# Decoder layer on one core: the key, value and query biases move from TensorE matmuls to VectorE adds, the query's behind the maximum and subtraction of the scores

## The chip, the cores and the metric

The kernel runs on one core of a Trainium2 chip. The metric is the device time of one launch in microseconds (us). Five engines work side by side, each through its own list of instructions in order, and meet only at semaphores: TensorE (PE in the profile, its weight loads PEld), VectorE (DVE), ScalarE (ACT), GpSimd (POOL), and SyncE (SP), which issues transfers.

## The reference

A decoder layer over 64 sequences of 64 tokens with 256 features (4096 tokens): three parts, each added to the residual. The first is self-attention without a softmax, with products of two learned maps for queries and keys and a norm for each head. The second is the cross-attention that the change touches. The third is a routed feed-forward part: 32 experts, 4 for each token, and a shared expert.

```python
x1 = x + self_attention(layernorm(x))
q = layernorm(x1) @ Wq.T + bq        # [tokens, 16 heads, 16]
k = ctx @ Wk.T + bk
v = ctx @ Wv.T + bv
att = softmax(scores(q, k)) @ v      # scores: head against head of one token
x2 = x1 + att @ Wo.T + bo
out = x2 + moe(rmsnorm(layernorm(x2)))   # top 4 of 32 experts, and a shared one
```

In the kernel the softmax of cross-attention runs, for each token, over its 16 heads, so queries and keys of a token meet in small 32x32 matmuls, four beside each other.

## The kernel before

The tokens are cut into 32 tiles of 128. The first two thirds of the launch are a software pipeline over these tiles, written out by hand: 39 steps, of which the first 10 (`HEAD`) and the last 7 are unrolled and 22 run as a hardware loop, two steps a turn. In step n, stage A0 works on tile n, A1 on tile n-1, A2 on n-2, B on n-3, T1 on n-4, T2 on n-5, C1 on n-6 and C2 on n-7. `st.on(B)` says that the step has a tile at that stage. `st.wait("kv_ps", B)` waits until the semaphore of that name has counted the tile at stage B. Within a step each engine does its share in the order in which its `step` function is written; nothing reorders it. The last third of the launch runs the experts and sums their rows; the change does not touch it.

What the change and the steps of the prediction touch, by tile names and lines of the kernel before:

- PE makes key and value of a tile in the PSUM bank TA (128x512). `bias` (line 526) writes the bias there by a matmul of the identity with the bias rows `b_x`, and `project` (line 530) adds two products with the context `c_t`; `kv_ps` then counts. The query is made the same way in S[:, 1], 128x256, by line 526 and line 530 with W_q; `Q_ps` counts. A matmul in fp32 shows as two records on PE.
- The output projection (line 530 with W_o) has a bias matmul too; that one stays.
- ACT copies key and value out of TA at the start of the next step (lines 790 and 763, `kv_cp`), and the query out of S just before the exponential of the scores (line 763, then line 852). Both go to the buffers k_p, v_p and q_p, which lie in the tile the profile calls w. DVE then transposes them (lines 978, 985, 1014).
- DVE takes the scores of a tile out of the bank KK: maximum over the keys (line 1118), subtraction of it (line 1121, output soft). ACT takes the exponential (line 852), and behind it in its order copies hT, the transposed normalised rows (line 763), for which PE waits at line 660 to make gate and up products and the router's logits. ACT's line 865 (eg) follows, and DVE waits for eg at line 1127 (top), its last piece of work in a step.
- The normalised row x1n for the query goes from DVE's statistics (lines 973 and 982, mv_b) over four small operations of ACT (r_b) to x1n (line 776); PE turns it (line 521, TB<-x1n), and behind that in PE's order stands the output projection, whose result DVE adds in line 1023.

The lines that wait and copy before the change, on ACT:

```python
st.wait("kv_ps", B)
st.wait("kt_ok", B + 2)
nc.scalar.copy(k_p[:, st.par(B), :, 0:DK], kv_heads(TA[:, 0:D]))
st.wait("vt_ok", B + 2)
copy(v_p[:, st.par(B), :, 0:DK], kv_heads(TA[:, D:2 * D]), "kv_cp")
```

Of the kernel before, what the change touches and what calls it, by code (L numbers as in the profile page):

```python
# [24 lines left out]
ALU = mybir.AluOpType  # L25
# [5 lines left out]
D = 256  # L31
H = 16
DK = D // H
KC = D // P
# [10 lines left out]

def decoder_layer_kernel(nc, a, out):
    NB, _, _ = a["x"].shape
    T = NB * L
    NT = T // P
# [21 lines left out]
    with ExitStack() as ctx:  # L71
        def sb(name, shape, dt=F32):
            return ctx.enter_context(nc.sbuf_tensor(name, shape, dt))

        def ps(name, shape, dt=F32):
            return ctx.enter_context(nc.psum_tensor(name, shape, dt))

        def sem(name):
            return ctx.enter_context(nc.semaphore(name))


        ident = sb("ident", [P, P])
# [19 lines left out]
        W_q = sb("W_q", [P, KC, D])  # L102
        W_o = sb("W_o", [P, KC, D])
        b_x = sb("b_x", [P, 4, D])
# [8 lines left out]
        lent = w2[:].rearrange("p e d -> p (e d)")  # L113
# [3 lines left out]
        prod = lent[:, 4096:8192].rearrange("p (n c) -> p n c", n=4)  # L117
# [23 lines left out]
        x1T = sb("x1T", [P, KC, P])  # L141
        c_t = sb("c_t", [P, 2, KC, P])
        q_p = prod[:, 0, :].rearrange("p (b h i) -> p b h i", b=2, h=H)
        k_p = prod[:, 1, :].rearrange("p (b h i) -> p b h i", b=2, h=H)
        v_p = prod[:, 2, :].rearrange("p (b h i) -> p b h i", b=2, h=H)
        q_t = prod[:, 3, 0:512].rearrange("p (c h t) -> p c h t", h=H, t=2)
        k_t = prod[:, 3, 512:1024].rearrange("p (c h t) -> p c h t", h=H, t=2)
        v_t = sb("v_t", [P, NP, H, 2])
# [99 lines left out]
        TA = ps("TA", [P, 512])  # L248
# [3 lines left out]
        S = ps("S", [P, 4, 512])  # L252
# [15 lines left out]
        s = {n: sem(n) for n in names}  # L268
# [58 lines left out]
        A0, A1, A2, B, T1, T2, C1, C2 = range(8)  # L327
# [30 lines left out]
        def token_tiles(eng, step):  # L358
# [3 lines left out]
            with eng.Fori(1, NT // 4) as turn:  # L362
                for q in range(4):
                    step(Step(eng, turn, q, 4))

        def gate(eng, tick):

            eng.sem_inc(tick, 1)
# [7 lines left out]
        def _(sp):  # L376
# [87 lines left out]
            def feed(st):  # L464
                if not st.fixed or st.n + 4 < MT:
                    sp.wait_ge(s["gx_ps"], st.done(0))
                    gate(sp, s["tick"])
                    load_rows(st.n + 4, st.q % 4)
# [31 lines left out]
        def _(pe):  # L500
            mm = nc.tensor.matmul
# [4 lines left out]
            for n in range(4):  # L506
                if n >= 2:
                    pe.wait_ge(s["fold_done"], n - 1)
                bank = S[:, n % 2, :].rearrange("p (k d) -> p k d", k=KC)
# [11 lines left out]
                    last = nc.tensor.transpose(bank[:, k * P:(k + 1) * P], src[:, k * P:(k + 1) * P], ident[:])  # L521
                last.then_inc(s[done], 1)

            def bias(bank, b):

                mm(bank, ident[:], b, start=True, stop=False)  # L526

            def project(bank, lhs, w, done, biased=False):
                for k in range(KC):
                    last = mm(bank, lhs[:, k, :], w[:, k], start=(k == 0 and not biased), stop=(k == KC - 1))  # L530
                last.then_inc(s[done], 1)

            def step(st):
                if st.on(A1):
                    st.wait("xT_ok", A1)
                    for n, bank, done in ((0, QQ, "q_ps"), (2, KK, "k_ps")):
# [3 lines left out]
                        for f in range(2):  # L540
                            for c in range(KC):
                                for k in range(KC):
                                    last = mm(bank[:, (f * KC + c) * P:(f * KC + c + 1) * P],  # L543
                                              w_f[:, n + f, k, c * P:(c + 1) * P], xT[:, k, :],
                                              start=(k == 0), stop=(k == KC - 1))
# [13 lines left out]
                    flip(TB, x1n, "x1T_ps")  # L559
                if st.on(C1):  # L560
                    st.wait("s_ok", A2)
                    bias(S[:, 2, 0:D], b_x[:, 3, :])
                    st.wait("attT_ok", C1)
                    project(S[:, 2, 0:D], attT, W_o, "Wo_ps", biased=True)
                if st.on(A2):
# [12 lines left out]
                if st.on(T2):  # L578
# [6 lines left out]
                    for c in range(NP):  # L585
                        for j in range(4):
                            r = slice(PADW * j, PADW * (j + 1))
                            last = mm(QQ[r, c * PADW:(c + 1) * PADW], v_s[r, st.par(T2), c, :], pr_t[r, c, :],  # L588
                                      start=True, stop=True)
                    last.then_inc(s["av_ps"], 1)  # L590
                if st.on(A1):
# [9 lines left out]
                    for b in range(2):  # L601
                        for c in range(KC):
                            for j in range(4):
# [3 lines left out]
                                          start=True, stop=True)  # L607
# [14 lines left out]
                if st.on(A2):  # L622
                    st.wait("kv_cp", B)
                    st.wait("v_ok", A1)
                    bias(TA[:], b_x[:, 1:3, :].rearrange("p n d -> p (n d)"))
                    pe.wait_ge(c_in[st.par(A2)], st.dma(A2))
                    project(TA[:], c_t[:, st.par(A2)], lent[:, 2048:3072].rearrange("p (k d) -> p k d", k=KC), "kv_ps", biased=True)
                if st.on(C1):
                    st.wait("h_ok", C1)
                    st.wait("acc_ok", C2)  # L630
# [3 lines left out]
                if st.on(B):  # L634
                    st.wait("attT_ok", C1)
                    st.wait("s_ok", A1)
                    bias(S[:, 1, 0:D], b_x[:, 0, :])
                    st.wait("x1T_ok", B)
                    project(S[:, 1, 0:D], x1T, W_q, "Q_ps", biased=True)
                if st.on(A0):  # L640
                    st.wait("xn_ok", A0)
                    st.wait("qf_ok", A1)
# [13 lines left out]
                if st.on(C1):  # L656
                    st.wait("hT_ok", C1)
                    for f in range(2):
                        for k in range(KC):
                            mm(TB[:, f * P:(f + 1) * P], w_sgu[:, k, f, :], hT[:, k, :],  # L660
                               start=(k == 0), stop=(k == KC - 1))
                    project(TB[:, D:D + E], hT, w_gate, "gu_ps")
                if st.on(A1):

                    st.wait("osq_ok", A1)
                    mm(S[:, 0, D:2 * D], headmask[:], osq[:], start=True, stop=True).then_inc(s["ms_ps"], 1)

            pipeline(pe, step)


# [71 lines left out]
        def _(act):  # L742
# [10 lines left out]
            def clear(first, last):  # L753
                for f in range(first, last):
                    act.dma_start(fill[f], zeros[:].rearrange("p (o d) -> p o d", o=1).to_broadcast([P, E * CAP // P // FILLS, D])  # L755
                                  ).then_inc(z_in, 16)
# [5 lines left out]
            def copy(dst_, src, done):  # L762
                nc.scalar.copy(dst_, src).then_inc(s[done], 1)  # L763
# [7 lines left out]
            def normal(dst_, src, mv, r, st, which, stage):  # L771

                st.wait(f"r_{which}_ok", stage)
                A_(r[:, 0:1], r[:, 2:3], ACT.Identity, scale=r[:, 1:2]).then_inc(s[f"nb_{which}_ok"], 1)
                st.wait(f"nb_{which}_ok", stage)
                A_(dst_[:], src, ACT.Identity, scale=r[:, 1:2], bias=r[:, 0:1]).then_inc(s["xn_ok" if which == "a" else "x1n_ok"], 1)
# [1 line left out]
            def tiles(bank):  # L778
                return bank.rearrange("p (k t) -> p k t", t=P)

            def kv_heads(bank):
                return bank.rearrange("p (h d) -> p h d", h=H)

            def step(st):
                if st.fixed and st.n < 3:
                    clear(2 + 2 * st.n, 4 + 2 * st.n)
                if st.on(B):
                    st.wait("kv_ps", B)
                    st.wait("kt_ok", B + 2)
                    nc.scalar.copy(k_p[:, st.par(B), :, 0:DK], kv_heads(TA[:, 0:D]))  # L790
                    st.wait("vt_ok", B + 2)
                    copy(v_p[:, st.par(B), :, 0:DK], kv_heads(TA[:, D:2 * D]), "kv_cp")
                if st.on(B):
                    st.wait("mv_b_ok", B)
                    A_(r_b[:, 2:3], mv_b[:, 0:1], ACT.Identity, scale=-1.0)
# [44 lines left out]
                if st.on(A0):  # L840
# [1 line left out]
                    A_(r_a[:, 2:3], mv_a[:, 0:1], ACT.Identity, scale=-1.0)  # L842
                    rsqrt((r_a[:, 0:1], r_a[:, 1:2]), mv_a[:, 1:2], eps[:, 0:1], 1.0, st, "ln_a_ok", "r_a_ok", A0)
                    normal(xn, x_t[:, st.par(A0), :], mv_a, r_a, st, "a", A0)
                if st.on(B):
                    st.wait("Q_ps", B)
                    st.wait("qt_ok", B + 2)
                    copy(q_p[:, st.par(B), :, 0:DK], kv_heads(S[:, 1, 0:D]), "Q_cp")
                if st.on(T1):
                    st.wait("scm_ok", T1)  # L850
                    st.wait("prt_ok", T1 + 1)
# [18 lines left out]
                if st.on(A1):  # L870
                    st.wait("ms_ps", A1)
                    rsqrt((osq[:], r_o[:]), S[:, 0, D:2 * D], eps[:, 0:1], 1.0 / DK, st, "ln_o_ok", "r_o_ok", A1)

            pipeline(act, step)


# [33 lines left out]
        def _(v):  # L910
            tt = nc.vector.tensor_tensor
# [49 lines left out]
            v.wait_ge(s["w_in"], 16 * 11)  # L961

            def step(st):
                if st.on(T2):

                    st.wait("pr_ok", T2)
                    st.wait("av_ps", T2 + 1)
                    nc.vector.transpose(pr_t[:].rearrange("p c i -> p (c i)"), pr.rearrange("p c i -> p (c i)")
                                        ).then_inc(s["prt_ok"], 1)
# [144 lines left out]
                if st.on(T1):  # L1114

                    st.wait("sc_ps", T1)
                    kk = KK[:].rearrange("p (c i) -> p c i", i=PADW)
                    nc.vector.tensor_reduce(mx[:], kk, X, ALU.max).then_inc(s["mx_ok"], 1)
                    st.wait("mx_ok", T1)
                    st.wait("pr_ok", T1 + 1)  # L1120
                    tt(scm, kk, mx[:].rearrange("p (c o) -> p c o", o=1).to_broadcast([P, NP, PADW]), ALU.subtract
                       ).then_inc(s["scm_ok"], 1)
                if st.on(C1):

                    st.wait("eg_ok", C1)
                    gate(v, s["tick"])
                    nc.vector.max(top[:], TB[:, D:D + E]).then_inc(s["top_ok"], 1)  # L1127
                    st.wait("top_ok", C1)
                    gate(v, s["tick"])
                    nc.vector.max_index(topi[:], top[:], TB[:, D:D + E]).then_inc(s["topi_ok"], 1)  # L1130
                    ts(dl[:], top[:, 0:TOPK], top[:, 0:1], None, ALU.subtract).then_inc(s["dl_ok"], 1)

            def causal4(m_):
                return m_[:].rearrange("p (j c l) -> p j c l", j=1, c=1).to_broadcast([P, 4, 2 * KC, L])

            pipeline(v, step)


# [273 lines left out]
```

## Time and profile before

| what | value |
|---|---|
| median of 3 runs | 1222.0 us (1220.71 to 1222.65) |
| the profiled execution | 1224.26 us, of which the span is 1222.6 us |
| mean granted clock of TensorE | 0.887 of full speed |
| PE busy | 943.0 us, 77% of the span |
| VectorE busy | 652.7 us, 53% |
| ScalarE busy | 521.3 us, 43% |
| GpSimd busy | 432.4 us, 35% |

Times of instructions are from the one profiled execution. A group row gives busy time and the mean of one record; idle time before an instruction stands in brackets with what ended it. "issue" is idle time for which the profile shows no awaited event. Windows cut the span at chosen times; PEclk there is the granted clock as a share of full speed. A step is measured here from one start of line 660 on PE to the next.

### The profile page before, as it was taken

Reading aid. Unit: us, or ns where it says so; the run is one execution under the profiler, and the core shown is the slowest. Engines: PE = TensorE matmul, PEld = TensorE weight load, DVE = VectorE, ACT = ScalarE, POOL = GpSimd, SP = SyncE. Lnnn points to the kernel's source line nnn. Section 1 sums busy time; section 2 is a strip of 40 time slices with the busy share of each in tenths; the row PEclk is TensorE's granted clock in tenths of the full one; section 3 lists DMA queues with packets and bytes.
Section 4 is the critical chain, followed back from the end, with each engine's and each line's share of the span. In section 5 each row is a group of like instructions: output and inputs, shape, how many; then the busy total and the mean of one; then the engine's idle time right before and its main releaser. Section 6 shows DMA issues by size and latency. Waiting matters only on the chain.

```text
span 1222.6 us, 41583 instructions
## 1 busy us (share of the span) xinstructions
PE 943.0 (77%) x14427; PEld 754.3 (62%) x14428; DVE 652.7 (53%) x2006; ACT 521.3 (43%) x1894; POOL 432.4 (35%) x485
## 2 busy tenths in 40 slices
PE   2226898898999999999999976628888888888400
PEld 2224777676777878787877855526666666666300
DVE  1002556656767677776878755522333333333498
ACT  1013555455555546465565622204444444444200
POOL 3000003342343434344443525643444444444300
PEclk8568999888989999999999988558999999999855
DMA  7999023340111111111111202313444444344498
GB/s 249 346 345 306 19 69 115 99 119 27 42 35 39 39 36 41 39 43 45 33 47 34 78 20 71 105 39 121 133 133 132 134 130 135 130 129 137 154 320 274
DMA packets 113563, 138.86 MB, mean 114 GB/s; under 512 B 14432, under 2 KB 100064, under 8 KB 113504
## 3 DMA queue, kind: packets, MB, share of 16 engines
q1 hardware_dynamic: 62688, 66.64, 18.4%
q0 software_dynamic: 17920, 37.84, 8.9%
q10 hardware_dynamic: 32896, 33.55, 8.3%
q8 instruction: 41, 0.67, 0.2%
q14 instruction: 18, 0.15, 0.1%
HBM read 62.29 MB, written 75.69 MB: 113 GB/s over the span
## 4 chain that ended last, share of the span: by engine, by line
PE 62%; DVE 11%; issue 10%; ACT 6%; ACTq 5%; POOL 3%; DMA 2%; DVEq 1%; SPq 0%; POOLq 0%
PE S L734 7%; PE KK L715 6%; PE QQ L715 6%; ACTq L755 5%; PE TA L530 5%; PE S L530 5%; PE KK L543 4%; PE QQ L543 4%; PE TB L660 3%; PE TB L521 3%; DVE w L1235 3%; PE KK L619 2%; PE TA L526 2%; PE S L605 2%; PE QQ L588 2%
## 5 line engine op out<-in xcount | busy, mean ns | idle before, releaser
L1336 POOL DMA_INDIRECT results<-v_s,dcol x160 | 153.2, 958 | 182.7 <-DVE v_s L1197 118.7
L1293 POOL DMA_INDIRECT expert_rows<-hrow,slot x128 | 123.7, 967 | 187.5 <-DVE slot L1113 145.9
L1300 POOL DMA_INDIRECT token_lists<-tid,slot x128 | 122.6, 958 | 39.0 <-issue 39.0
L1308 POOL TENSOR_TENSOR resid<-resid,y 128x256 f32 (+1 forms) x32 | 23.0, 720 | 306.4 <-DVE y L1045 286.7
L734 PE MATMUL S<-w,v_t 128*128 x320 | 105.8, 413 | 0.7 <-DVE v_s L1197 0.7
L1197 DVE COPY v_s<-S 128x256 f32<-128x256 f32 x160 | 67.8, 425 | 60.9 <-PE S L734 50.7
L1127 DVE MAX8 top<-TB 128x8 f32<-128x32 f32 x32 | 6.4, 200 | 148.7 <-ACT eg L865 148.7
L715 PE MATMUL KK<-w,kblk 128*128 x320 | 84.6, 387 | 0.0
L715 PE MATMUL QQ<-w,kblk 128*128 x320 | 84.2, 386 | 0.0
L842 ACT ACTIVATE r_a<-mv_a 128x1 f32<-128x1 f32 x32 | 6.5, 203 | 180.5 <-DVE mv_a L1104 147.5
L605 PE MATMUL S<-qf,kblk 32*128 32x64 f32 x1024 | 42.4, 296 | 38.3 <-ACT kblk L828 30.8
L530 PE MATMUL TA<-w,c_t 128*128 128x512 f32 x128 | 67.2, 652 | 0.0
L729 PE MATMUL S<-ident,ao 128*128 128x128 f32 x160 | 44.5, 278 | 29.3 <-DVE ao L1190 28.9
L543 PEld LDWEIGHTS QQ<-xT,w 128*128 128x128 f32 x512 | 64.5, 198 | 2.6 <-ACT xT L763 0.9
L543 PE MATMUL QQ<-xT,w 128*128 128x128 f32 x512 | 64.7, 281 | 0.5 <-ACT xT L763 0.5
L605 PEld LDWEIGHTS S<-qf,kblk 32*128 32x128 f32 x1024 | 37.8, 204 | 42.8 <-issue 42.8
L1190 DVE TENSOR_TENSOR ao<-KK,ao 128x128 f32<-128x128 f32 x80 | 23.3, 292 | 73.9 <-ACT ao L892 72.9
L543 PE MATMUL KK<-xT,w 128*128 128x128 f32 x512 | 62.4, 275 | 0.0
L1190 DVE TENSOR_TENSOR ao<-QQ,ao 128x128 f32<-128x128 f32 x80 | 23.3, 292 | 71.9 <-ACT ao L892 71.9
L543 PEld LDWEIGHTS KK<-xT,w 128*128 128x128 f32 x512 | 59.8, 192 | 0.0
L734 PEld LDWEIGHTS S<-w,v_t 128*128 128x128 f32 x320 | 48.0, 189 | 17.9 <-issue 1.3
L619 PE MATMUL KK<-w 32*32 32x32 f32 x4096 | 48.1, 203 | 14.0 <-issue 14.0
(228 smaller groups left out, 2322.0 us busy)
## 6 DMA issues: line engine op xcount, KB each, us to landing
expert_rows<-zeros ACTq DMA_DIRECT2D x8, 4096.0 KB, 28.0
soft<-expert_rows SPq DMA_DIRECT2D x160, 128.0 KB
w<-results SPq DMA_DIRECT2D x32, 512.0 KB, 4.8
w<-in_w SPq DMA_DIRECT2D x5, 2048.0 KB
x_t<-in_x SPq DMA_DIRECT2D x32, 128.0 KB
c_t<-in_ctxT SPq DMA_DIRECT2D x32, 128.0 KB
out<-soft SPq DMA_DIRECT2D x32, 128.0 KB, 3.5
results<-v_s,dcol POOLq DMA_INDIRECT x160
```

The costliest lines, as they stand in the source:

```text
L530: last = mm(bank, lhs[:, k, :], w[:, k], start=(k == 0 and not biased), stop=(k == KC - 1))
L543: last = mm(bank[:, (f * KC + c) * P:(f * KC + c + 1) * P], w_f[:, n + f, k, c * P:(c + 1) * P], xT[:, k, :], start=(k == 0), stop=(k == K ...
L605: last = mm(S[:, j, (b * KC + c) * L:(b * KC + c + 1) * L], kblk[r, c * 2 + b].rearrange("p m l -> p (m l)"), qf[r, c, b * L:(b + 1) * L], ...
L619: last = mm(KK[r, c * PADW:(c + 1) * PADW], q_t[r, c].rearrange("p h t -> p (h t)"), k_t[r, c].rearrange("p h t -> p (h t)"), start=True, ...
L715: last = mm(bank[:, 0:D], xgT[:, st.par(1), k, :], w13[:, bass.ds(e, 1), k, :].rearrange("p o f -> p (o f)"), start=(k == 0), stop=(k == K ...
L734: mm(S[:, 2 + st.par(3), 0:D], agT[:, st.par(3), :], w2[:, bass.ds(e, 1), :].rearrange("p o d -> p (o d)"), start=True, stop=True).then_in ...
L755: act.dma_start(fill[f], zeros[:].rearrange("p (o d) -> p o d", o=1).to_broadcast([P, E * CAP // P // FILLS, D])).then_inc(z_in, 16)
L1190: tt(ag[:, st.par(1), :], (QQ, KK)[st.par(1)][:, FF:2 * FF], sg[:, st.par(1), :], ALU.mult).then_inc(s["ag_ok"], 1)
L1197: nc.vector.tensor_copy(eo[:, st.par(3, 4), :], S[:, 2 + st.par(3), 0:D]).then_inc(s["eo_ok"], 1)
L1293: gp.indirect_dma_start(out=expert_rows_d, out_offset=bass.IndirectOffsetOnAxis(ap=slot[:, st.par(C3), k:k + 1], axis=0), in_=hrow[:, st.p ...
L1300: gp.indirect_dma_start(out=list_d, out_offset=bass.IndirectOffsetOnAxis(ap=slot[:, st.par(C3), k:k + 1], axis=0), in_=tid[:, st.par(C3), ...
L1336: gp.indirect_dma_start(out=results_d, out_offset=bass.IndirectOffsetOnAxis(ap=dcol[:, st.par(SCATTER, 8):st.par(SCATTER, 8) + 1], axis=0) ...
```

## The change

Two bias matmuls for each tile go from PE. The two copies of key and value on ACT and the copy of the query on ACT go as well. DVE gets two additions that read PSUM and the bias rows and write the same buffers: one of 128x512 for key and value, which is the first thing in its step, and one of 128x256 for the query, between the subtraction of the scores and `top`. The semaphores keep their names: `kv_cp` and `Q_cp` are now counted by DVE.

```diff
+        kv_p = prod[:, 1:3, :].rearrange("p n (b h i) -> p n b h i", b=2, h=H)
@@ PE
                     st.wait("v_ok", A1)
-                    bias(TA[:], b_x[:, 1:3, :].rearrange("p n d -> p (n d)"))
                     pe.wait_ge(c_in[st.par(A2)], st.dma(A2))
-                    project(TA[:], c_t[:, st.par(A2)], lent[:, 2048:3072].rearrange("p (k d) -> p k d", k=KC), "kv_ps", biased=True)
+                    project(TA[:], c_t[:, st.par(A2)], lent[:, 2048:3072].rearrange("p (k d) -> p k d", k=KC), "kv_ps")
...
-                    bias(S[:, 1, 0:D], b_x[:, 0, :])
                     st.wait("x1T_ok", B)
-                    project(S[:, 1, 0:D], x1T, W_q, "Q_ps", biased=True)
+                    project(S[:, 1, 0:D], x1T, W_q, "Q_ps")
@@ ACT
-                if st.on(B):
-                    st.wait("kv_ps", B)
-                    st.wait("kt_ok", B + 2)
-                    nc.scalar.copy(k_p[:, st.par(B), :, 0:DK], kv_heads(TA[:, 0:D]))
-                    st.wait("vt_ok", B + 2)
-                    copy(v_p[:, st.par(B), :, 0:DK], kv_heads(TA[:, D:2 * D]), "kv_cp")
...
-                if st.on(B):
-                    st.wait("Q_ps", B)
-                    st.wait("qt_ok", B + 2)
-                    copy(q_p[:, st.par(B), :, 0:DK], kv_heads(S[:, 1, 0:D]), "Q_cp")
@@ DVE
+                if st.on(B):
+                    st.wait("kv_ps", B)
+                    st.wait("kt_ok", B + 2)
+                    st.wait("vt_ok", B + 2)
+                    tt(kv_p[:, :, st.par(B), :, 0:DK], TA[:].rearrange("p (n h d) -> p n h d", n=2, h=H),
+                       b_x[:, 1:3, :].rearrange("p n (h d) -> p n h d", h=H), ALU.add).then_inc(s["kv_cp"], 1)
                 if st.on(T2):
...
                        ).then_inc(s["scm_ok"], 1)
+                if st.on(B):
+                    st.wait("Q_ps", B)
+                    st.wait("qt_ok", B + 2)
+                    tt(q_p[:, st.par(B), :, 0:DK], heads(S[:, 1, 0:D]), heads(b_x[:, 0, :]), ALU.add).then_inc(s["Q_cp"], 1)
```

On PE, in the second half of a step of the hardware loop, this stood before (KK is the scores, TA key and value, the second L530 row into S the query):

```order
L619 MATMUL KK<-w 32x32 x64
L526 MATMUL TA<-b_x,ident 128x512
L530 MATMUL TA<-w,c_t 128x512 x2
L521 MATMUL TB<-ident,hrow 128x128 x2
L526 MATMUL S<-b_x,ident 128x256
L530 MATMUL S<-W_q,x1T 128x256 x2
L521 MATMUL QQ<-ident,xn 128x128 x2
L653 MATMUL S<-w,vblk 32x64 x16
L660 MATMUL TB<-hT,w_sgu 128x128 x4
```

And this stands there now (line numbers have moved by a few):

```order
L619 MATMUL KK<-w 32x32 x64
L530 MATMUL TA<-w,c_t 128x512 x2
L525 MATMUL TB<-ident,hrow 128x128 x2
L530 MATMUL S<-W_q,x1T 128x256 x2
L525 MATMUL QQ<-ident,xn 128x128 x2
L651 MATMUL S<-w,vblk 32x64 x16
L658 MATMUL TB<-hT,w_sgu 128x128 x4
```

The two matmuls of the bias rows are gone, and all else keeps its order.

On DVE, from the maximum of the scores over the end of a step into the next one, this stood before:

```order
L1118 TENSOR_REDUCE mx<-KK 128x16
L1121 TENSOR_TENSOR soft<-KK,mx 128x512
L1127 MAX top<-TB 128x8
L1130 MAX_INDEX topi<-top,TB 128x8
L1131 TENSOR_SCALAR dl<-top 128x4
L968 STREAM_TRANSPOSE pr_t<-soft 128x512
L973 BN_STATS st_b<-resid 128x6
L978 STREAM_TRANSPOSE w<-w 128x16x16x2
L982 BN_AGGR mv_b<-st_b 128x2
```

And this stands there now:

```order
L1109 TENSOR_REDUCE mx<-KK 128x16
L1112 TENSOR_TENSOR soft<-KK,mx 128x512
L1117 TENSOR_TENSOR w<-S,b_x 128x16x16
L1122 MAX top<-TB 128x8
L1125 MAX_INDEX topi<-top,TB 128x8
L1126 TENSOR_SCALAR dl<-top 128x4
L953 TENSOR_TENSOR w<-TA,b_x 128x2x16x16
L959 STREAM_TRANSPOSE pr_t<-soft 128x512
L964 BN_STATS st_b<-resid 128x6
L969 STREAM_TRANSPOSE w<-w 128x16x16x2
L973 BN_AGGR mv_b<-st_b 128x2
```

The query's addition stands ahead of `top`, and the addition for key and value ahead of the step's first transpose and of the statistics mv_b.

## Rows read from the trace of the kernel before

**Rows 1.** The page, parts 1 and 4: engines, and the chain that ended last
```profile
PE 943.0 (77%) x14427; PEld 754.3 (62%) x14428; DVE 652.7 (53%) x2006; ACT 521.3 (43%) x1894; POOL 432.4 (35%) x485
PE 62%; DVE 11%; issue 10%; ACT 6%; ACTq 5%; POOL 3%; DMA 2%; DVEq 1%; SPq 0%; POOLq 0%
```
**Rows 2.** Windows from one line 660 to the next: window, length, PE busy, PEclk, DMA
```profile
112.42:126.68 14.26, 12.21 (x123) 1.00 0.48 156
...
178.79:202.22 23.43, 20.48 (x404) 0.93 0.38 122
...
271.08:296.67 25.59, 21.77 (x404) 0.87 0.12 36
...
635.39:654.14 18.75, 18.41 (x404) 1.00 0.13 39
654.14:673.05 18.91, 18.57 (x405) 1.00 0.13 40
673.05:691.81 18.76, 18.41 (x405) 1.00 0.14 44
```
**Rows 3.** Groups by line: busy us, mean ns of one
```profile
L1121 DVE TENSOR_TENSOR soft<-KK,mx 128x512 f32<-128x512 f32 x32 | 22.1, 691 | 1.1
```
**Rows 4.** Timeline of PE in one step: start, length, what
```profile
641.92 0.38 PE L521 MATMUL TB<-ident,x1n 128*128 128x128 f32 x2
...
648.51 1.13 PE L526 MATMUL TA<-b_x,ident 128*128 128x512 f32 x2
649.48 1.88 PE L530 MATMUL TA<-w,c_t 128*128 128x512 f32 x4
...
651.41 0.60 PE L526 MATMUL S<-b_x,ident 128*128 128x256 f32 x2
651.85 1.03 PE L530 MATMUL S<-W_q,x1T 128*128 128x256 f32 x4
...
654.14 1.16 PE L660 MATMUL TB<-hT,w_sgu 128*128 128x128 f32 x8 [0.16 <-ACT hT L763]
```
**Rows 5.** Timeline of VectorE in the same step
```profile
643.74 0.42 DVE L1023 TENSOR_TENSOR resid<-resid,S 128x256 f32 x1 [0.45 <-PE S L530]
...
652.23 0.69 DVE L1121 TENSOR_TENSOR soft<-KK,mx 128x512 f32<-128x512 f32 x1
```
**Rows 6.** Timeline of ScalarE in the same step
```profile
640.83 0.60 ACT L776 ACTIVATE x1n<-resid,r_b 128x256 f32 x1
...
652.92 0.37 ACT L763 COPY w<-S 128x256 f32<-128x256 f32 x1
653.19 0.63 ACT L852 ACTIVATE soft<-soft 128x512 f32<-128x512 f32 x1
```
**Rows 7.** Timeline of ScalarE, a step with the loop's jump
```profile
582.80 0.60 ACT L776 ACTIVATE x1n<-resid,r_b 128x256 f32 x1
```
**Rows 8.** Timeline of PE in that step
```profile
583.64 0.41 PE L521 MATMUL TB<-ident,x1n 128*128 128x128 f32 x2
```
**Rows 9.** Who waited for whom on VectorE, 200 to 700 us: total, times, longest
```profile
DVE top L1127 <- ACT eg L865: 115.4, 25, 9.0
```
**Rows 10.** Timeline of PE in a long step
```profile
287.90 0.32 PE L619 MATMUL KK<-w 32*32 32x32 f32 x6 [2.37 <-issue]
288.15 2.08 PE L526 MATMUL TA<-b_x,ident 128*128 128x512 f32 x2
290.02 3.62 PE L530 MATMUL TA<-w,c_t 128*128 128x512 f32 x4
...
296.67 0.60 PE L660 MATMUL TB<-hT,w_sgu 128*128 128x128 f32 x3 [0.45 <-ACT hT L763]
```
**Rows 11.** Timeline of PE, an idle stretch at full clock
```profile
549.78 0.51 PE L588 MATMUL QQ<-pr_t,v_s 32*32 32x32 f32 x28 [1.14 <-issue]
```
**Rows 12.** Timeline of PE in the drain of the pipeline
```profile
723.55 0.44 PE L521 MATMUL TB<-ident,x1n 128*128 128x128 f32 x2 [3.75 <-ACT x1n L776]
...
724.37 1.91 PE L530 MATMUL S<-W_o,attT 128*128 128x256 f32 x4
```

More of the change, by code:

```diff
@@ L364, in token_tiles, with heads @@
                     step(Step(eng, turn, q, 4))
+        def heads(flat):
+            return flat.rearrange("p (h d) -> p h d", h=H)
         def gate(eng, tick):
@@ L522, in flip @@
                 last.then_inc(s[done], 1)
-            def bias(bank, b):
-                mm(bank, ident[:], b, start=True, stop=False)
             def project(bank, lhs, w, done, biased=False):
@@ L561, in step @@
                     st.wait("s_ok", A2)
-                    bias(S[:, 2, 0:D], b_x[:, 3, :])
+                    mm(S[:, 2, 0:D], ident[:], b_x[:, 3, :], start=True, stop=False)
                     st.wait("attT_ok", C1)
@@ L779, in tiles @@
                 return bank.rearrange("p (k t) -> p k t", t=P)
-            def kv_heads(bank):
-                return bank.rearrange("p (h d) -> p h d", h=H)
             def step(st):
```

## The prediction

> **What bounds the kernel now.** I read the page first. PE is busy for 943.0 of 1222.6 us, and the chain that ended last lies on PE for 62% of the span, with 11% on VectorE and 10% idle "issue" [rows 1]. Averages over the whole launch say little here, since the change touches only the pipeline over token tiles, so I cut the span at the starts of line 660, one window for each step. From 271.08 to 691.81 there are 21 such windows; the first and the last three stand in [rows 2]. In the clean ones PE is busy 18.41 of 18.75 us at full clock, 18.57 of 18.91, and so on. It looks like a kernel with nothing left but PE.
>
> The timelines of one step show that it isn't so simple. At the end of the step PE waits 0.16 us for hT [rows 4]. hT is copied by ScalarE right behind the exponential at 653.19, which stands behind the query's copy at 652.92 [rows 6]. VectorE's subtraction, for which the exponential waits, ended at 652.23 + 0.69 = 652.92 [rows 5]. VectorE worked without a gap from line 1023, where it had waited 0.45 us for PE, to that subtraction; its only large idle time is at `top`, 115.4 us in 25 steps, 4.6 us each [rows 9], and `top` waits for what PE makes from hT. So two loops of nearly one length turn beside each other: PE's own work (18.41 us a step), and the loop line 660, eg, VectorE's whole step, exponential, hT, line 660. In a clean step the second has only about 0.4 us of air.
>
> The long steps are another matter. Of the 21 windows 7 are over 20 us, together 155.0 us, 22.1 each; the other 14 take 265.7, 18.98 each. In the first long one PE is idle 2.37 us at "issue", and then the bias matmul's start and its successor's lie 1.87 us apart (288.15 to 290.02) [rows 10], where a clean step has 0.97 [rows 4]; the granted clock of the window is 0.87 [rows 2], so PE ran at the lower of its two levels, 1.2 GHz, for a while behind the stall. There PE is late and VectorE waits. The four steps from 178.79 to 271.08 (23.1 us each) are of that kind too.
>
> **The change part by part.**
>
> PE loses the bias of key and value, 648.51 to 649.48, 0.97 us, and the query's, 651.41 to 651.85, 0.44 us [rows 4]: 1.41 us a step at 2.4 GHz.
>
> VectorE gains an addition of 128x512 out of PSUM. The trace has its like: line 1121, 128x512 with one operand from PSUM, 691 ns [rows 3]. The bounds are 0.6 us (neighbours that don't wait for each other overlap a little) and 1.2 us, if the waits on three semaphores and the strided output of 16 elements in 32 are paid beside it; I take 0.69, as the form is the same. It opens the step, ahead of everything VectorE hands on. The query's addition is 128x256, like line 1023's 0.42 us [rows 5]. It stands where VectorE now idles 4.6 us for eg [rows 9], and Q_ps is there by 652.9 or, without biases, before it. So it costs nothing; without that cover it would cost 0.42 a step, 12 us in all.
>
> ScalarE loses the query's copy between subtraction and exponential: 652.92 to 653.19, 0.27 us off the second loop, of which 0.04 stay for the handoff. The two copies for key and value go from a place where ScalarE afterwards waits for VectorE's statistics, so they give nothing.
>
> A clean step, then. VectorE's statistics come 0.69 later, so ScalarE's x1n does too. In the step with the loop's jump x1n ends at 583.40 and PE's flip starts at 583.64 [rows 7, 8]: 0.24 us is handoff, no slack, and the whole 0.69 passes on through the flip to the output projection, to line 1023 and to the subtraction. In the other step x1n ends at 641.43 and the flip starts at 641.92 [rows 4, 6]: 0.25 us of slack, so 0.44 passes on, and VectorE's own 0.69 less its 0.45 of waiting is smaller than that. Then the end of the step: subtraction at 652.92 + 0.44 = 653.36, handoff 0.04, then 0.95 from the exponential's start to line 660 (653.19 to 654.14): 654.35, a step of 18.96 instead of 18.75. The step with the jump comes to 18.91 + 0.69 - 0.11 = 19.49, where 0.11 is my value for what of the query's copy lay on the path (between nothing and its 0.27). The mean is 19.2 against 18.83: **clean steps get 0.4 us longer**, and PE, with 17.0 us of work left, waits 2.2 us in each. What is late next is x1n, then hT.
>
> A long step gains. PE is late behind the "issue" stall, and all that stands between the stall and line 660 gets shorter: 1.41 us, or 2.3 where the key and value bias ran at 1.2 GHz (1.87 instead of 0.97); exponential and hT are no longer behind Q_ps, so the wait of 0.45 at line 660 [rows 10] goes too; against that 0.44 from x1n. That is 1.4 to 2.3 us, and never below 19.2.
>
> The sum, against the profiled execution:
>
> - Filling, 112.42 to 178.79, four steps in which no expert routing runs and the chain lies on PE: 1.4, 1.7, 1.7 and 2.3, together **-7.1**.
> - 178.79 to 271.08, four long steps: three at 2.3 and one at 1.6, **-8.5**.
> - 271.08 to 691.81: the 7 long steps 13.0 less, the 14 clean ones at 19.2 instead of 18.98, 3.1 more: **-9.9**.
> - Drain, 691.81 to 755.62: one long step, -2.3; in two more PE waits for x1n (3.75 us in one [rows 12]), which comes 0.69 later, but line 660 no longer waits for the query's copy behind two biases, 1.4 and 1.8 less by the step's two prices: **-4.1**.
>
> Together -29.6. I put 3 us against it for stretches at 1.2 GHz that the new idle time may bring, one or so in the pipeline: -26.6. The profiled execution took 1224.3 (a span of 1222.6 and 1.7 around it), which lies 2.3 above the median of the runs; 1222.0 - 26.6 = 1195.4, say **1196**.
>
> **The clock.** After PE's 3.75 us of idling before x1n, the output projection took 1.91 us where the query's, of the same shape, takes 1.03 at full clock [rows 4, 12]; so idle time can cost the clock. But an idle stretch of 1.14 us [rows 11] went by at full clock, and the step from 112.42 to 126.68 had PE busy only 12.21 of 14.26 us at a granted clock of 1.00 [rows 2]. The new clean step has 2.2 us of waiting, in three or four pieces, which is like that step. The Trainium skill, in "TensorE: Matmul & The Clock Gate", Part 1, speaks against the change: it says that the throttled state is the default and only activity releases it, so that engine time freed on PE can come back as slower matmuls. By the rows the sum stays as it is; by that rule each step would be in danger, which is the second rival.
>
> **The rivals.**
>
> *PE's time comes back in full*, 0.14. If x1n and the subtraction have more slack than I read, each of 32 tiles gives 1.41 us, and ten or so give 0.9 more: 45 + 9 = 54, 1168. For it speaks PE's 98% busy share; against it that VectorE went without a gap from line 1023 to the subtraction.
>
> *The clock falls in clean steps*, 0.13, the one that ends slower. PE idles before hT and before x1n, and the matmuls behind (lines 660 to 543, over 3.6 us of work ahead of the output projection) run at 1.2 GHz. That is some 3.6 us more for a step and goes straight into both loops. From 8 steps of the 25 in the middle on it eats the whole gain (29.6 / 3.6); with 14 it is 50 - 30 = +20, 1242.
>
> *VectorE's addition is dear*, 0.16. At 1.2 us instead of 0.69 every step of the 28 with that stage loses 0.5 more: +14, 1210.
>
> *The stalls take the gain*, 0.07. If an "issue" stall ends when its instructions have come, whenever PE asks, shorter matmuls only make it longer. Then long steps stay, clean ones lose 0.4 and the filling gives 5: 1221, no change that can be told. The Trainium skill's "Runtime: NRT & Kernel Launch", Instruction fetch mechanics, has engines fetch their instructions in blocks through a queue of their own, which would make it so.
>
> **How the numbers follow.** My forecast, 1182 to 1206, has 0.50; more gain 0.14; 1206 to 1219.5 has 0.16; within 0.2% (1219.6 to 1224.4, about what a measurement of this kernel can tell from no change) 0.07; slower 0.13. Faster by over 0.2% is then 0.80. A range of 1174 to 1222 leaves out the slower cases and half of the full price, 0.2.
>
> **What would show it.** Line 526 keeps one form, for the output projection. VectorE's addition from TA stands at 0.65 to 0.75 us, the one from S in the wait for eg, whose total in 200 to 700 us falls from 115 to some 85. Line 1023 still waits for PE a little. Clean windows are 19.0 and 19.5 us, with PE at 17.0 busy; PE's waits list x1n, xn and hT with 2 us a step together; long windows are rarer than 7 and none is above 24. I am wrong if clean windows are below 18.5 (then x1n had slack), or if the granted clock is under 0.95 in steps without an "issue" stall.

## The result and the profile after

The changed kernel takes 1265.8 us (median of 4 runs, 1264.97 to 1273.66; a fifth on record, 1255.99, is not in it), the kernel before 1222.3 beside it: a ratio of 1.035, with a 95% interval of 1.0285 to 1.0412. It is slower by 3.5%, where the prediction had 1196. The profiled execution took 1273.66 us.

The page of the changed kernel, its parts 1, 3 and 4, beside [rows 1]. The row q8 is the queue that brings instructions, with its packets and megabytes:

```profile
span 1272.0 us, 41302 instructions
PE 949.3 (75%) x14299; PEld 758.4 (60%) x14300; DVE 686.2 (54%) x2070; ACT 505.8 (40%) x1798; POOL 434.0 (34%) x485
...
q8 instruction: 130, 2.13, 0.8%
...
PE 66%; issue 11%; DVE 9%; ACTq 5%; ACT 3%; POOL 3%; DMA 2%; DVEq 1%; SPq 0%; POOLq 0%
```

PE has 128 matmul records fewer and is busy 6 us more. The same part of the page of the kernel before:

```profile
span 1222.6 us, 41583 instructions
...
q8 instruction: 41, 0.67, 0.2%
```

The program has become shorter, and yet 130 packets (pieces of one transfer) of instructions were fetched instead of 41, each of some 16.4 KB (2.13 MB by 130). The row was on the page before the prediction too, and no part of the working looked at it.

Who waited for whom on the changed kernel, from 200 to 700 us (engine, line, tile, what ended the wait: us in total, times, longest), beside [rows 9]:

```profile
DVE top L1122 <- ACT eg L850: 50.7, 22, 2.8
DVE w L1117 <- PE S L530: 41.9, 20, 3.4
...
PE KK L619 <- issue: 30.1, 22, 2.1
...
PE QQ L543 <- issue: 24.5, 10, 2.9
```

VectorE's wait at `top` has fallen from 115.4 us to 50.7, further than the forecast's 85, because VectorE now waits 41.9 us for PE at the query's addition, which stands ahead of `top`. And PE now idles in line 619 in every step, and at line 543, the first matmul of the loop, once in each turn of two steps. The kernel before has no such wait at line 543 within its loop.

PE's timeline over one long step of the changed kernel, beside [rows 4] and [rows 10]:

```profile
421.57 1.16 PE L658 MATMUL TB<-hT,w_sgu 128*128 128x128 f32 x8
...
426.36 3.44 PE L543 MATMUL QQ<-xT,w 128*128 128x128 f32 x16 [2.75 <-issue]
429.63 2.06 PE L543 MATMUL KK<-xT,w 128*128 128x128 f32 x16
...
440.23 1.28 PE L619 MATMUL KK<-w 32*32 32x32 f32 x76 [1.61 <-issue]
441.44 3.78 PE L530 MATMUL TA<-w,c_t 128*128 128x512 f32 x4
...
447.66 1.16 PE L658 MATMUL TB<-hT,w_sgu 128*128 128x128 f32 x8
```

Behind both stalls of this step the matmuls are slow: the sixteen matmuls of line 543 take 3.44 us behind 2.75 us of idling, where the next step's take 1.95; key and value take 3.78 where [rows 4] has 1.88. A shorter stall, 1.13 us in the next step, leaves the clock at 1.00. The windows show both kinds of step, and then the whole of the 21 steps and what follows them, first of the changed kernel (window, length, busy time of PE, PEld, DVE, ACT and POOL or of PE alone, PEclk, DMA share, GB/s):

```profile
421.57:447.66 26.09, 21.66 (x407) 0.80 0.13 43
447.66:466.56 18.90, 17.57 (x407) 1.00 0.10 26
...
263.94:735.26 471.32, 413.92 (x8408) 338.69 (x8401) 329.36 (x1029) 229.33 (x735) 175.84 (x188) 0.88 0.13 38
735.26:1272.00 536.74, 373.87 (x2935) 287.99 (x2929) 246.68 (x724) 183.94 (x780) 217.65 (x229) 0.84 0.42 134
```

And of the kernel before:

```profile
271.08:691.81 420.73, 400.26 (x8485) 329.11 (x8485) 307.12 (x987) 237.82 (x799) 173.85 (x187) 0.97 0.14 39
```

The 21 steps take 471.3 us instead of 420.7: 50.6 more, of a span that grew by 49.4. All of the loss is in the hardware loop. There the granted clock is 0.88 instead of 0.97, and PE is busy 13.7 us more, though it has less to do. How the loss divides is read best against the same change without these stalls (with 35 small matmuls, below), whose 21 steps take 415.93 us with PE busy for 379.52: of the 55.4 us between them, 34.4 are longer busy time at the lower clock and 21.0 are idling.

The two additions cost what was reckoned (groups by line of the changed kernel; us, mean ns, idle before):

```profile
L953 DVE TENSOR_TENSOR w<-TA,b_x 128x512 f32<-128x512 f32 x32 | 22.0, 687 | 3.0 <-issue 2.8
...
L1117 DVE TENSOR_TENSOR w<-S,b_x 128x256 f32<-128x256 f32 x32 | 13.6, 424 | 60.4 <-PE S L530 60.3
```

687 ns against the 691 of [rows 3]. That is their own time; in front of the query's addition, which was to be free, VectorE waits 60.3 us for PE in the whole launch.

### The profile page after: what moved, and what is told of

It reads as the page before. It is cut to its first block, busy times and chain, and to the rows that moved or that the text cites. A ratio compares the mean times of both kernels' runs of the same rounds, so it can differ in the third digit from the quotient of the medians.

```text
span 1272.0 us, 41302 instructions
## 1 busy us (share of the span) xinstructions
PE 949.3 (75%) x14299; PEld 758.4 (60%) x14300; DVE 686.2 (54%) x2070; ACT 505.8 (40%) x1798; POOL 434.0 (34%) x485
## 3 DMA queue, kind: packets, MB, share of 16 engines
q8 instruction: 130, 2.13, 0.8%
## 4 chain that ended last, share of the span: by engine, by line
PE 66%; issue 11%; DVE 9%; ACTq 5%; ACT 3%; POOL 3%; DMA 2%; DVEq 1%; SPq 0%; POOLq 0%
PE TA L530 9%; PE S L732 6%; PE S L530 6%; PE QQ L713 6%; PE KK L713 6%; ACTq L753 5%; PE QQ L543 5%; PE KK L543 4%; PE KK L619 4%; PE TB L525 3%; PE TB L658 3%; PE S L605 3%; PE QQ L588 3%; DVE w L1230 2%; PE S L727 2%
## 5 line engine op out<-in xcount | busy, mean ns | idle before, releaser
L530 PE MATMUL TA<-w,c_t 128*128 128x512 f32 x128 | 99.8, 924 | 1.3 <-issue 1.3
L543 PE MATMUL QQ<-xT,w 128*128 128x128 f32 x512 | 81.4, 326 | 25.0 <-issue 24.5
L543 PEld LDWEIGHTS QQ<-xT,w 128*128 128x128 f32 x512 | 78.6, 238 | 30.7 <-issue 28.5
L619 PE MATMUL KK<-w 32*32 32x32 f32 x4096 | 54.8, 205 | 44.0 <-issue 43.9
L619 PEld LDWEIGHTS KK<-w 32*32 32x32 f32 x4096 | 47.1, 117 | 47.2 <-issue 45.0
L543 PE MATMUL KK<-xT,w 128*128 128x128 f32 x512 | 67.1, 285 | 1.1 <-issue 1.0
L543 PEld LDWEIGHTS KK<-xT,w 128*128 128x128 f32 x512 | 65.0, 204 | 1.5 <-issue 1.5
L605 PE MATMUL S<-qf,kblk 32*128 32x64 f32 x1024 | 38.0, 284 | 32.5 <-ACT kblk L817 30.2
L1002 DVE SCALAR_TENSOR_TENSOR qf<-QQ,f_b,tq 128x256 f32<-128x256 f32 x32 | 15.4, 483 | 85.0 <-ACT tq L791 85.0
L713 PEld LDWEIGHTS QQ<-w,kblk 128*128 128x128 f32 x320 | 57.2, 200 | 4.8
```

The costliest lines, as they stand in the source:

```text
L543: last = mm(bank[:, (f * KC + c) * P:(f * KC + c + 1) * P], w_f[:, n + f, k, c * P:(c + 1) * P], xT[:, k, :], start=(k == 0), stop=(k == K ...
L605: last = mm(S[:, j, (b * KC + c) * L:(b * KC + c + 1) * L], kblk[r, c * 2 + b].rearrange("p m l -> p (m l)"), qf[r, c, b * L:(b + 1) * L], ...
L619: last = mm(KK[r, c * PADW:(c + 1) * PADW], q_t[r, c].rearrange("p h t -> p (h t)"), k_t[r, c].rearrange("p h t -> p (h t)"), start=True, ...
L713: last = mm(bank[:, 0:D], xgT[:, st.par(1), k, :], w13[:, bass.ds(e, 1), k, :].rearrange("p o f -> p (o f)"), start=(k == 0), stop=(k == K ...
```

## The experiments

**The place of the loop.** The theory, called F below: nothing in the change's arithmetic is to blame. PE's instructions come in blocks, and by its new place the loop lies over one block more than PE keeps, so that it is fetched anew in each turn. The rivals are C, the clock that falls by PE's own waiting, and V, the dear additions on VectorE. To move the loop without touching the pipeline's work, small matmuls go ahead of it, where PE waits for the weights anyway:

```diff
             pe.wait_ge(s["fold_done"], 4)
+            for _ in range(14):
+                mm(S[0:32, 2, 0:32], ident[0:32, 0:32], ident[0:32, 0:32], start=True, stop=True)
             pe.wait_ge(s["w_in"], 16 * 11)
```

> The changed kernel with 14 small 32x32 matmuls into an unused part of bank S, issued by PE while it waits for the weights, before the pipeline. They do nothing but move PE's hardware loop 56 instructions later, to where it begins in the kernel before (15 fp32 matmuls of four instructions less 4 waits were taken from the unrolled head). Theory F (the loop lies badly in the stream of PE's instructions, and each turn fetches it anew): the instruction queue q8 goes from 130 packets back to about 41, the issue waits at QQ and KK in the loop vanish, granted clock over 0.88, time 1190 to 1205. Theory C (PE's own waits for x1n, hT and xn let the clock fall, the stalls are a side effect): q8 may change, but the time stays within 1% of 1266. Theory V (the additions on VectorE are dear): also about 1266, with q8 whatever.

Measured: 1230.5 us (10 runs), the kernel before on the same chip 1234.0; ratio 0.997, interval 0.9946 to 0.9995. Its page:

```profile
q8 instruction: 41, 0.67, 0.2%
```

The 3.5% are gone with 14 useless matmuls. C and V are out as causes of the loss, and F has its packets. F's 1190 to 1205 us was missed by some 25 us, of which the kernel before shows 12 too (1234.0 beside this run, 1222.3 beside the first); more on the rest below.

> The kernel before with 49 such matmuls in the same place: its loop begins 196 instructions later, which is where the changed kernel's loop begins within a block of 256 instructions. All biases stay on PE, all copies on ScalarE. Theory F: q8 rises from 41 to about 130 packets, PE gets issue waits in every step of the loop, and the time rises by 30 to 70 us to 1250 to 1290. Theories C and V: within 0.5% of 1222, since nothing on the engines' work has changed.

The same lines, with 49, in the kernel before. Measured: 1304.0 us (4 runs) against 1234.0; ratio 1.0565, interval 1.05 to 1.0631. No bias had moved, and the kernel before lost 5.7%, more than the change did. The time is 14 us above F's 1250 to 1290, and 12 of them are in the kernel before too. Its page, and PE's timeline at the head of a turn:

```profile
q8 instruction: 131, 2.15, 0.7%
```

```profile
530.62 3.52 PE L545 MATMUL QQ<-xT,w 128*128 128x128 f32 x16 [2.59 <-issue]
```

The stall is the changed kernel's, 2.59 us here and 2.75 there, at the same matmul, with slow matmuls behind it (3.52 and 3.44 us). The low clock is not what the stalls need to cost time: in another turn's first step PE stalls three times (2.82, 1.44 and 1.00 us) at a granted clock of 1.00, and the step takes 24.62 us where a clean one takes 18.75 (window, length, PE busy, PEclk, DMA share, GB/s):

```profile
345.87:370.49 24.62, 18.83 (x404) 1.00 0.07 19
```

> The changed kernel with one such matmul: the loop moves by 4 instructions. If the loop begins within the last 4 instructions of a block and F is right, this is enough: q8 at 41 and about 1200. If the place of its end or another limit counts, q8 stays at 130 and the time near 1266. C and V: 1266.

`range(1)` in the changed kernel: 1274.1 us (one run), q8 at 130 packets. The loop's start isn't within the last four instructions of a block.

> The changed kernel with 35 such matmuls, 140 instructions later: the loop would begin near 5513, in the middle of a block, and end near 7192, one block further on than before. F by blocks spanned (8 is too many, 7 fits): start in block 21, end in block 28, so 8 blocks, q8 near 130 and 1250 to 1270. If only the start within a block counted: q8 near 41 and about 1200. C and V: 1266.

`range(35)`: 1209.5 us (one run), q8 at 41. F by blocks spanned, as it stood, missed here: it had eight blocks and some 130 packets. Either the rule or my reckoning of the place was off.

I then counted again. By its code PE's program has 1335 matmuls ahead of the loop before the change and 1320 after, 414 and 410 in a turn of the loop. The traces hold PE's weight loads, matmuls, waits and branches as single records. A matmul in fp32 is four of them (two weight loads and two matmuls), a transpose or one of the few in bf16 is two, and many waits have none of their own. From the branch at the end of one turn to the next there are 1663 records in the kernel before and 1647 in the changed one, 32 fewer than I had reckoned, and ahead of the first such branch 6976 and 6908. What PE fetches ahead of its first record no trace shows. If that is 62 to 109 instructions, or so many beyond whole blocks, both kernels and all four runs agree with one rule for blocks of 256: a loop over seven is kept, one over eight is not. That offset is fitted to them and shown by nothing else. With 80 for it, and four for each small matmul:

| kernel | loop, by records and 80 | blocks it lies over | q8 packets |
|---|---|---|---|
| before | 5394 to 7056 | 21 to 27, seven | 41 |
| after | 5342 to 6988 | 20 to 27, eight | 130 |
| after, 1 | 5346 to 6992 | 20 to 27, eight | 130 |
| after, 14 | 5398 to 7044 | 21 to 27, seven | 41 |
| after, 35 | 5482 to 7128 | 21 to 27, seven | 41 |
| before, 49 | 5590 to 7252 | 21 to 28, eight | 131 |
| before, 16 | 5458 to 7120 | 21 to 27, seven | 41 |
| after, 49 | 5538 to 7184 | 21 to 28, eight | 113 |

The row of q8 for a single turn shows how the packets come, first for 426.36 to 471.23 us of the changed kernel, then for 530.62 to 577.10 of the kernel before with 49 matmuls:

```profile
q8 instruction: 9, 0.15, 1.5%
q8 instruction: 9, 0.15, 1.4%
```

From 298 to 691 us, within its loop, the kernel before fetches no packet at all. The loop's 11 turns have 10 jumps back, and 10 times nine packets are the 89 and 90 extra ones; PE's stalls at line 543 are 10 too. So a refetched turn brings the loop's eight blocks by count and one more. The last two rows of the table were run after the rule was made. The last is its test, because the loop begins there in the middle of a block, far from its start; its end is only some 16 instructions inside the eighth block.

> The changed kernel with 49 matmuls: the loop begins 56 instructions later than with 35. By my count of blocks the loop then lies over eight blocks of 256 instructions instead of seven; F by blocks spanned: q8 near 130, issue waits in each turn, 1255 to 1275. F by where the loop begins (within a few instructions of a block's edge): q8 at 41 and 1205 to 1225.

Measured: 1273.0 us (one run), with the stalls back. Its page, and its waits on PE from 270 to 700 us:

```profile
q8 instruction: 113, 1.85, 0.7%
```

```profile
PE QQ L545 <- issue: 23.0, 7, 3.8
PE KK L621 <- issue: 21.1, 14, 1.8
```

That is 72 packets more: nine at each of eight of the ten jumps back. At the other two there is no stall at line 545, and the turn at 421 us begins with a clean step (window, length, PE busy, PEclk, DMA share, GB/s):

```profile
419.03:438.67 19.64, 17.57 (x404) 1.00 0.13 43
```

Where the loop begins doesn't decide, how many blocks it lies over by count does; but over eight it is refetched at most jumps, not at every one, and why two went free stays open. The Trainium skill, "Runtime: NRT & Kernel Launch", Instruction fetch mechanics, has TensorE keep 2048 instructions, in blocks of 256, fetched in sequence. The packets' 16.4 KB agree with 256 instructions of 64 bytes. Eight blocks would by that just fit; in the runs a loop over seven is never refetched, and one over eight is, with nine packets a turn. If the ninth is the block behind the loop, fetched ahead of the jump back, a loop over seven needs eight places and one over eight needs nine. That fits the counts, but which block the ninth is no run shows.

**What the change is worth at a good place.**

> The changed kernel with 35 small matmuls ahead of the pipeline again, now timed. Theory F with a good place: the change itself is worth 1.5 to 2.5% once the loop no longer fetches itself anew, ratio to the kernel before 0.975 to 0.985. Rival R (the one profile was a lucky run, and the place of 14 matmuls is as good): ratio 0.995 to 1.000, as with 14.

Measured: 1214.9 us (9 runs) against 1225.1; ratio 0.988, interval 0.9839 to 0.9925. Neither expectation was met: the change gains 1.2%, less than F's 1.5% and more than R's 0.5%.

> The kernel before, its loop moved by 16 matmuls (64 instructions) so that it ends at the same place within a block as the changed one with 35. F as I hold it: q8 stays at 41, and what is gained or lost by the place alone shows here: within 0.5% of the kernel before if only the fetching of each turn counts. Rival P (the place counts in finer ways too, and the gain of the 35 is the place's, not the change's): ratio 0.98 to 0.99.

Measured: 1242.6 us (12 runs) against 1225.1; ratio 1.0105, interval 1.0072 to 1.0138. q8 stays at 41. Both expectations missed: the place alone costs 1%, where F had at most 0.5% and P a gain. It moves the changed kernel too, which has 0.997 with 14 matmuls and 0.988 with 35, neither with extra packets. More than half of this second effect lies ahead of the loop. The kernels compared here reach line 543 (or 545) for the fourth tile within 127 to 130 us, but the step that begins at 178.79 us in the kernel before begins at 189.83 in this one, 11.0 of the 18.7 us between their profiles; with 35 matmuls in the changed kernel it begins at 174.54, with 14 at 185.01, 10.5 of 18.1 us. (A second profile with 35 has 177.32, so that about 3 us of this is chance.) From 127 us to that step, first the kernel before and then this one (window, length, PE busy, PEclk, DMA share, GB/s), and PE's waits for "issue" at the scores within it, first before again (us in total, times, longest):

```profile
127.00:178.79 51.79, 46.10 (x1016) 0.97 0.07 20
127.00:189.83 62.83, 51.84 (x1016) 0.86 0.06 17
```

```profile
PE KK L619 <- issue: 1.8, 2, 1.2
PE KK L621 <- issue: 5.7, 3, 2.3
```

The matmuls are the same, the "issue" stalls are longer and the clock behind them is lower. The rest of the effect sits in such stalls at the small matmuls (lines 590, 607 and 621) in other steps; what sets them was not found. The small matmuls put the loop at one place, but not the unrolled steps ahead of it, from which the change also took instructions. Against the kernel before that was moved to end at the same place, the change is worth 0.988 / 1.0105 = 0.978; with the loop beginning at the same place, 0.997. At the places measured the change itself is 0.3% to 2.2% faster; other places were not tried.

Two clean steps of the changed kernel with 35 matmuls, by windows (the engines as above), and what PE waited for in them:

```profile
545.19:564.08 18.89, 17.59 (x401) 14.37 (x401) 15.43 (x49) 10.58 (x36) 8.35 (x10) 1.00 0.15 41
564.08:583.72 19.64, 17.56 (x401) 14.54 (x401) 15.53 (x49) 10.58 (x36) 8.51 (x10) 1.00 0.14 41
266.52:682.45 415.93, 379.52 (x8408) 310.81 (x8401) 325.90 (x1029) 222.84 (x735) 173.65 (x187) 0.97 0.13 39
```

```profile
563.00 0.44 PE L527 MATMUL QQ<-ident,xn 128*128 128x128 f32 x2 [1.14 <-ACT xn L776]
564.08 1.16 PE L660 MATMUL TB<-hT,w_sgu 128*128 128x128 f32 x8
571.40 0.41 PE L527 MATMUL TB<-ident,x1n 128*128 128x128 f32 x2 [0.62 <-ACT x1n L776]
```

18.89 and 19.64 us: the prediction's 18.96 and 19.49. PE waits for xn and, in the step with the loop's jump, 0.62 us for x1n, at a granted clock of 1.00. PE is busy 17.6 us, 0.8 less than before and not 1.41. Waits of this length do not cost the clock.

**Which part gains and which costs.**

> The changed kernel with 35 matmuls, and VectorE's addition for key and value moved from the start of the step to behind mv_b, so that x1n isn't later for it; PE's stream is as with 35. Theory X (the addition costs a clean step through x1n, PE's flip and the output projection): clean windows of 18.9 and 19.65 us become 18.7 and 19.3, PE's wait for x1n goes, and the time is 3 to 8 us below that with 35. Rival V (VectorE's own 0.65 us is on its loop wherever it stands): the same time within 2 us.

Against the changed kernel with 35 matmuls (the same lines go from the start of the step):

```diff
                     nc.vector.bn_aggr(mv_b[:], st_b[:]).then_inc(s["mv_b_ok"], 1)
+                if st.on(B):
+                    st.wait("kv_ps", B)
...
+                    tt(kv_p[:, :, st.par(B), :, 0:DK], ..., ALU.add).then_inc(s["kv_cp"], 1)
```

Measured: 1202.9 us (6 runs) against 1225.1; ratio 0.981, interval 0.9752 to 0.9868, the fastest kernel here, 12 us below that with 35 where X had 3 to 8. Its windows (PE alone):

```profile
596.46:615.62 19.16, 17.72 (x400) 1.00 0.16 42
577.81:596.46 18.65, 17.55 (x401) 1.00 0.14 41
```

The clean pair of steps goes from 38.53 to 37.81 us, and PE's wait for x1n is gone from it. V had said that VectorE's time is on its loop wherever it stands, and would have left the windows alone; it falls. The intervals of the two ratios overlap, so that it is the windows that show it, not the whole time. The pair still takes no less than the 37.66 of the kernel before (18.75 and 18.91): in clean steps the change gains nothing even so.

> The kernel before with the query's part of the change alone (bias matmul and ScalarE's copy out, VectorE's addition behind the subtraction in), and 25 small matmuls, so that the loop ends where it does in the changed kernel with 35. Theory X (the query's addition is free, the key and value one is what lengthens clean steps): clean windows of 18.5 to 18.7 us, shorter than before's 18.75 and 18.91; ratio to the kernel before 0.98 to 0.99. Rival Y (the gain of the long steps comes from the 0.97 us of the key and value bias): ratio 0.995 to 1.01, as with the kernel before moved by 16.

```diff
-                    bias(S[:, 1, 0:D], b_x[:, 0, :])
...
-                    copy(q_p[:, st.par(B), :, 0:DK], kv_heads(S[:, 1, 0:D]), "Q_cp")
...
+                    tt(q_p[:, st.par(B), :, 0:DK], ..., ALU.add).then_inc(s["Q_cp"], 1)
```

Measured: 1217.5 us (5 runs) against 1227.9; ratio 0.992, interval 0.9892 to 0.9948. The clean windows are 18.65 and 18.90 us, against 18.75 and 18.91 before; X had 18.5 to 18.7 for both. The gain is smaller than X had it and lies outside Y's 0.995 to 1.01. The query's addition costs a clean step nothing, and gives it almost nothing.

> The changed kernel with the query's part undone (bias matmul on PE and copy on ScalarE as before), and 26 small matmuls. Theory X: clean windows of 19.1 and 19.8 us, as the query's copy is back between subtraction and exponential; long steps 1 us shorter than before; ratio 0.99 to 1.00. Rival Y: nearly all of the gain of the changed kernel with 35, 0.985 to 0.99.

```diff
-                    project(S[:, 1, 0:D], x1T, W_q, "Q_ps")
+                    mm(S[:, 1, 0:D], ident[:], b_x[:, 0, :], start=True, stop=False)
+                    project(S[:, 1, 0:D], x1T, W_q, "Q_ps", biased=True)
```

and ScalarE's copy of the query back. Measured: 1227.2 us (10 runs) against 1227.9; ratio 0.9996, interval 0.9965 to 1.0027. Clean windows 18.99 and 19.58, 0.9 us more for the pair than before, where X had 1.2. The whole time is X's, and not Y's 0.985 to 0.99. What the windows show is the cost: alone at the start of VectorE's step, the key and value addition lengthens clean steps as the full change does. How the gain divides is not shown. By count both kernels end their loop where the kernel before, moved, took 1.0105; against that one the query's part is worth 0.982 and the key and value part 0.989, so that both gain, and the effect of the place is as large as what is to be divided.

## Why the prediction was wrong

*The reading of a clean step* held. Two loops of nearly one length; the addition at 0.69 us (0.687); passed on through x1n and the output projection; the query's addition free in the wait for eg; the pair of clean steps at 38.45 us, which measured 38.53 where the loop is kept. That this costs instead of giving, though PE was 98% busy, was right, and moving the addition behind mv_b confirmed the way through x1n. One figure in it was off: PE was to be busy 17.0 us and is busy 17.6. And free in the wait for eg the query's addition is in clean steps alone; in long ones PE is late with the query, and VectorE waits in front of it (20.8 us in 8 steps from 200 to 700 us with 35 matmuls).

*The step that failed* is the one on the stalls: "A long step gains", with the stalls themselves taken as given, as many and as long as before. The sum has no term for what the removed matmuls do to the place of the loop in PE's own instructions. Against the same change with the loop over seven blocks that term is 46 us (1.035 against 0.997) or 57 us (against 0.988), and 70 us for the kernel before with 49 matmuls, so larger than the whole sum of -26.6. One of the rivals named the fetching of instructions and had the mechanism only in part: it let stalls stay, not multiply, and gave 1221.

*The rival that ended slower* had the sign and the look of it, a clock that falls in many steps, and 1242 us. It was not the mechanism. The clock fell behind fetch stalls (0.80 in the window from 421.57), not in clean steps behind PE's waits for xn, x1n and hT of up to 1.14 us, at which it stayed at 1.00.

*The sum apart from the fetching* was too high too. It said 26.6 us; at the two places measured the change gives 3.5 and 10.2. The term for the loop, -9.9, is -4.8 in the profile with 35 matmuls (420.73 to 415.93) and +1.1 in that with 14 (to 421.80, from the same windows). The term for the four steps from 178.79 to 271.08, -8.5, is -0.3 with 35 (91.98 us) and -2.9 with 14 (89.42). The term for the filling, -7.1, is -4.3 with 35 and +6.2 with 14, by the start of the step at 178.79 us; the one for the drain, -4.1, is -4.6 and -0.3 for all that follows the 21 steps. The clean steps came out nearly as reckoned: of the 21 windows with 35 matmuls 17 are not over 20 us and take 19.29 each, where the sum had 19.2. It is the long ones that gave less than the 1.4 to 2.3 us each: the other four windows take 22.0 each, where the seven before took 22.1. They are fewer, not shorter. The stalls fall in other steps in each kernel, so whether the removed matmuls shorten a step in which one falls, or only lengthen the stall, stays open.

*The line of tests* in the prediction worked: it named a granted clock under 0.95 in steps without a stall as what would show it wrong, and within the 21 steps the profile shows the clock low only where there is a stall.

## What to carry to other kernels

When a change adds or removes instructions ahead of or in a hardware loop, compare the instruction queue's packets before and after; a jump by about the loop's blocks times its jumps back means that the loop is fetched anew, and a few idle instructions ahead of it show at once how much of the difference that is. Two versions of such a kernel are comparable only with the loop kept, and at more than one place, because the place alone moved the time here by as much as the change did. Where two engines' loops have nearly one length, an addition's price depends on what is queued behind it: put it behind the result that the other engines wait for.

## What the runs showed of the hardware

A TensorE loop that by count lies over eight blocks of 256 instructions was refetched with nine packets at a jump back, at all ten jumps in two kernels (89 and 90 packets more) and at eight of ten in a third (72); one over seven blocks never was. In the two kernels timed that cost 3.5% and 5.7% of the launch, in "issue" stalls of 2 to 3 us at the head of a turn (3.8 in the third), behind which matmuls often ran at 1.2 GHz, but not always: one step of 24.62 us with three stalls had a granted clock of 1.00. Even without such refetching, the place alone moved the time by 1%, more than half of it in unrolled steps ahead of the loop. Waits of PE of 0.6 and 1.1 us on other engines, with 17.6 us of work in steps of 18.9 and 19.6, left the clock at 2.4 GHz.
